# Own values ahead of x1's transposes and the first scores, and a subtraction on GpSimd split around a root

## The chip, the cores and the metric

The kernel runs on one Trainium2 chip, the same program on its 8 cores, each with its own 2 of the 16 sequences. No core talks to another. A core has five engines that run their own queues in program order: TensorE (PE in the profile) multiplies, with PEld for its weight loads, VectorE (DVE), ScalarE (ACT), GpSimd (POOL), and SyncE (SP), which issues the loads. The metric is the device time of the slowest core in microseconds. Lower is better.

## The reference

One post-norm decoder layer in float32 on x (16, 64, 512) with a context of the same shape:

```python
# x: (16, 64, 512), ctx: (16, 64, 512)
x = layernorm(x + autocorrelation(x))                    # FFT, top 6 lags, softmax over them
# attention: 16 query heads, 4 key/value heads, head size 96
hidden = concat([ctx, x], axis=1)                        # 128 keys per sequence
q = x @ Wq.T ; k = hidden @ Wk.T ; v = hidden @ Wv.T
p = softmax(q @ k.T / sqrt(96))
x = layernorm(x + (p @ v) @ Wo.T)
# feed forward, width 1376, weights tiled four times, low rank terms added
x = layernorm(x + ffn(x))
```

Keys and values have two halves: those of the context, and those of the normalised rows x1 themselves. The text calls the latter own keys and own values.

## The kernel before

A core holds its 2 x 64 = 128 rows in one tile. The first part (to about 24 us) computes the autocorrelation by small Fourier matmuls and ends in X1T, the rows before their scaling, transposed. The factor 1/sqrt(variance) is a `root` on GpSimd (L708); from it ScalarE makes a diagonal DG, TensorE turns that into a row (L406), and VectorE multiplies X1T by it to get X1N (L825).

The attention then goes through four groups v = 0 to 3, one per key/value head with its 4 query heads. For each group TensorE computes the queries (`queries`, L250), the scores (`score`, L347), turns the probabilities (`turn_probs`, L356), multiplies them by the values (`attend`, L365) and projects the result (L370). Between these steps other engines work in turn: ScalarE copies the queries from PSUM to QC (L627 and L629; for group 0 VectorE does it), VectorE takes the row maximum (L840), ScalarE the exponentials (L637), VectorE normalises into PX (L848) and copies the turned probabilities (L855). ScalarE also rounds the output weights of each group, WOH (L619). Behind the exponentials of group 0 it copies x1's transposed rows out of PSUM (L647), then the queries of group 1.

The order is written out by hand. Every engine runs its queue in that order, and semaphores make it wait. On TensorE the stretch in question reads: queries of group 0, own keys (L250 with WKV), transposes of x1 (L410), scores of group 0, queries of group 1, own values (`values`, L265 to L267), probabilities of group 0 turned, scores of group 1, context values, queries of group 2. The own keys go to the score step by way of ScalarE (L587, L589).

The values use a split of each float32 operand in a rounded part and a rest: `values` multiplies high by high, high by rest and rest by high, for four chunks, twelve matmuls of 384 columns. High parts: WVH (GpSimd, L716) and X1H (ScalarE, L612). Rests, all on GpSimd: WVL (L721), X1L (L723). GpSimd's queue reads: cast to WVH, root, WVL, X1L, CTXL, and then the rests of the output weights (WOL, L729), one for each group behind ScalarE's WOH.

Of the kernel before, what the change touches and what calls it, by code (L numbers as in the profile page):

```python
# [7 lines left out]
F32 = mybir.dt.float32  # L8
F32R = mybir.dt.float32r
BF16 = mybir.dt.bfloat16  # L10
ALU = mybir.AluOpType
# [61 lines left out]
def decoder_layer(nc, xT, ctxT, wkT, wvT, wqT, woT, w13, w2T, a13, b13, a2, fwd_even, fwd_odd, inverse, consts, eye, out):  # L73
    ctx = ExitStack()
    with ctx:
        def sb(name, shape, dt=F32):
            return ctx.enter_context(nc.sbuf_tensor(name, [P] + shape, dt))
# [4 lines left out]
        def sem(name):  # L82
            return ctx.enter_context(nc.semaphore(name))


        with ExitStack() as first_use:
            WQ, WO, W13, WKV, FT, FOLD, SQ, WVH = (
                first_use.enter_context(nc.sbuf_tensor(name, [P] + shape, dt))
                for name, shape, dt in (("WQ", [KV, KD, G * HD], F32), ("WO", [KV, CH, D], F32), ("W13", [4, 2, FQ], F32),
                                        ("WKV", [2, KD, KV * HD], F32), ("FT", [7, P], F32), ("FOLD", [KD, ROWS], F32),  # L90
                                        ("SQ", [4, ROWS], F32), ("WVH", [R * 4 * FQ], F32R)))
# [8 lines left out]
        X1H, X1L, A2 = sb("X1H", [KD, ROWS], F32R), sb("X1L", [KD, ROWS], F32R), sb("A2", [R, 4, FQ])  # L100
        WVH = WVH[:, 0:KD * KV * HD].rearrange("p (k f) -> p k f", k=KD)

        WVL = sb("WVL", [KD, KV * HD], F32R)
# [6 lines left out]
        WK, WV = WKV[:, 0], WKV[:, 1]  # L110
# [35 lines left out]
        xspec, corr_b, turned, wspec, even_b, odd_b, kproj, kown, vproj, vown = bk[0:2], bk[2:4], [bk[4], bk[3]], [bk[5], bk[0]], bk[2], bk[1], bk[6], bk[5], bk[7], bk[6]  # L146
# [22 lines left out]
        kx_ps, vx_ps, kx_out, vx_out = sem("kx_ps"), sem("vx_ps"), sem("kx_out"), sem("vx_out")  # L169
# [3 lines left out]
        ctx_hi, ctx_lo, wv_hi, wv_lo, x1_hi, x1_lo = sem("ctx_hi"), sem("ctx_lo"), sem("wv_hi"), sem("wv_lo"), sem("x1_hi"), sem("x1_lo")  # L173
# [47 lines left out]
        def _(pe):  # L221
# [22 lines left out]
            def project_t(dst, wts, act, done, chunks=range(CH), pairs_out=None):  # L244

                for m in chunks:
                    for i, k in enumerate((0, 3, 1, 2)):
                        if pairs_out and m == 0 and i % 2 == 0:
                            pe.wait_ge(pairs_out, 1 + i // 2)
                        ins = pe.matmul(dst[:, m * P:(m + 1) * P], wts[:, k, m * P:(m + 1) * P], act[:, k, :],  # L250
                                        start=i == 0, stop=i == KD - 1)
                if m == CH - 1:
                    ins.then_inc(done, 1)
# [8 lines left out]
            def values(dst, hi, lo, done):  # L262

                for k in range(KD):
                    pe.matmul(dst[:, 0:KV * HD], hi[:, k, :], WVH[:, k, :], start=k == 0, stop=False)  # L265
                    pe.matmul(dst[:, 0:KV * HD], hi[:, k, :], WVL[:, k, :], start=False, stop=False)  # L266
                    ins = pe.matmul(dst[:, 0:KV * HD], lo[:, k, :], WVH[:, k, :], start=False, stop=k == KD - 1)  # L267
                ins.then_inc(done, 1)
# [61 lines left out]
            def queries(v):  # L330
                pe.wait_ge(loaded[f"wq{v}"], 16)
                if v >= 2:
                    pe.wait_ge(q_out, v - 1)
                project_t(q_b[v % 2], WQ[:, v], X1N, q_ps)
# [16 lines left out]
            def turn_probs(v):  # L351
                pe.wait_ge(p_normed, v + 1)
                if v >= 1:
                    pe.wait_ge(pt_out, v)
                for u in range(4):
                    ins = pe.transpose(pt_b[:, u * P:(u + 1) * P], PX[:, v % 2, u, :], EYE)  # L356
                ins.then_inc(pt_ps, 1)
# [48 lines left out]
            pe.matmul(rstd_b[:, 0:ROWS], ONES[:], DG[:], start=True, stop=True).then_inc(rstd_ps, 1)  # L406
            project_t(q_b[0], WQ[:, 0], X1T, q_ps, range(2, CH))
            project_t(kown, WK, X1N, kx_ps, range(CH), x1n_out)
            for k in range(KD):
                ins = pe.transpose(x1r_b[:, k * P:(k + 1) * P], X1N[:, k, :], EYE)  # L410
            ins.then_inc(x1r_ps, 1)
            score(0)
            queries(1)
            pe.wait_ge(wv_hi, 1)
            pe.wait_ge(wv_lo, 1)
            pe.wait_ge(x1_hi, 1)
            pe.wait_ge(x1_lo, 1)
            values(vown, X1H, X1L, vx_ps)
            turn_probs(0)
            score(1)  # L420
            pe.wait_ge(ctx_hi, 1)
# [268 lines left out]
        @block.gpsimd  # L690
        def _(pool):
            pool.memset(epsb[:], EPS).then_inc(eps_set, 1)
            pool.wait_ge(eps_set, 1)
            pool.memset(ROOT_WEIGHT[:], float((2.0 / D) ** 0.5)).then_inc(weight_set, 1)
            pool.wait_ge(weight_set, 1)
            pool.memset(ROOT_WEIGHT[0:1, :], float((1.0 / D) ** 0.5)).then_inc(weight_set, 1)
            pool.memset(ONES[:], 1.0).then_inc(ones_set, 1)
            pool.memset(T2[:], 0.0).then_inc(t2_cleared, 1)
            pool.memset(BS[:].bitcast(F32), 0.0).then_inc(bs_cleared, 1)


            pool.wait_ge(xs_copied, 3)
            pool.memset(XS[0:1, 0, 0, :], 1.0).then_inc(edges_set, 1)
            pool.memset(XS[0:1, 0, 1:3, :], 0.0).then_inc(edges_set, 1)

            def root(n):

                pool.tensor_tensor(RSTD[:, n, :], vh[:, n, :], MINUS_HALF, ALU.pow).then_inc(rooted, 1)  # L708

            pool.wait_ge(loaded["b13"], 16)  # L710
            pool.tensor_copy(B13H[:], B13[:]).then_inc(bs_hi, 1)
            pool.wait_ge(bs_hi, 1)
            pool.tensor_tensor(B13L[:], B13[:], B13H[:].bitcast(F32), ALU.subtract).then_inc(bs_lo, 1)
            pool.wait_ge(loaded["wv"], 16)
            pool.wait_ge(prods_done, 2)
            pool.tensor_copy(WVH, WV).then_inc(wv_hi, 1)  # L716
            pool.wait_ge(wv_hi, 1)
            pool.wait_ge(loaded["consts"], 16)
            pool.wait_ge(var_out, 1)
            root(0)  # L720
            pool.tensor_tensor(WVL[:], WV, WVH.bitcast(F32), ALU.subtract).then_inc(wv_lo, 1)  # L721
            pool.wait_ge(x1_hi, 1)
            pool.tensor_tensor(X1L[:], X1N[:], X1H[:].bitcast(F32), ALU.subtract).then_inc(x1_lo, 1)  # L723
            pool.wait_ge(ctx_hi, 1)
            pool.tensor_tensor(CTXL[:], CTX[:], CTXH[:].bitcast(F32), ALU.subtract).then_inc(ctx_lo, 1)

            for v in range(KV):
                pool.wait_ge(wo_hi, v + 1)
                pool.tensor_tensor(WOL[:, v], WO[:, v], WOH[:, v].bitcast(F32), ALU.subtract).then_inc(wo_lo, 1)  # L729
            for i, q in enumerate((slice(0, 1), slice(1, 4))):  # L730
                pool.wait_ge(w13_hi, i + 1)
                pool.tensor_tensor(W13L[:, q], W13[:, q], W13H[:, q].bitcast(F32), ALU.subtract).then_inc(w13_lo, 1)  # L732

            pool.wait_ge(measured, 1)
            root(1)
            pool.memset(HFT[:, 2, :], 0.0).then_inc(hft_cleared, 1)
            pool.wait_ge(h_done, 2)
            pool.tensor_tensor(HS[:], Hb[:, 0, :], Hb[:, 1, :], ALU.add).then_inc(pair_folded, 1)
            pool.wait_ge(measured, 2)
            root(2)  # L740
# [270 lines left out]
```

## Time and profile before

| | us |
|---|---|
| median of 2 runs (80.83 to 81.83) | 81.33 |
| the profiled execution, its own time | 81.17 |
| its span, core 2, the slowest (the cores: 77.3 to 79.4) | 79.4 |
| TensorE matmul busy | 69.2 |
| TensorE weight loads busy | 60.1 |
| VectorE busy | 43.1 |
| ScalarE busy | 39.9 |
| GpSimd busy | 34.4 |

The span runs from the first to the last instruction of a core; the own time is 1.8 us longer. Busy times of engines overlap, so they don't add up. A busy share near 1 in a stretch says that the engine sets the pace there; the time lines then tell what it waits for where it stands. Records of successive matmuls overlap too: the time that one takes from the engine is the distance between two starts.

### The profile page before, as it was taken

Reading aid. Unit: us, or ns where it says so; the run is one execution under the profiler, and the core shown is the slowest. Engines: PE = TensorE matmul, PEld = TensorE weight load, DVE = VectorE, ACT = ScalarE, POOL = GpSimd, SP = SyncE. Lnnn points to the kernel's source line nnn. Section 1 sums busy time; section 2 is a strip of 40 time slices with the busy share of each in tenths; the row PEclk is TensorE's granted clock in tenths of the full one; section 3 lists DMA queues with packets and bytes.
Section 4 is the critical chain, followed back from the end, with each engine's and each line's share of the span. In section 5 each row is a group of like instructions: output and inputs, shape, how many; then the busy total and the mean of one; then the engine's idle time right before and its main releaser. Section 6 shows DMA issues by size and latency. Waiting matters only on the chain.

```text
span 79.4 us, 1324 instructions; the slowest of 8 cores (77.3 to 79.4 us)
## 1 busy us (share of the span) xinstructions
PE 69.2 (87%) x469; PEld 60.1 (76%) x469; DVE 43.1 (54%) x113; ACT 39.9 (50%) x107; POOL 34.4 (43%) x29
## 2 busy tenths in 40 slices
PE   3999459888899999999998999999999999999600
PEld 1368159778899989999987969888986899996300
DVE  1130793255306703433407997999968753796550
ACT  6147391104029389999749779995002435431000
POOL 6800200033459974939700972999960030400020
PEclk9999975999999999999999999999999999999999
DMA  1789999999999999999799940000000000000003
GB/s 10 236 145 240 276 344 319 301 328 316 334 322 381 324 378 324 358 320 246 256 275 197 183 143 0 0 0 0 0 8 0 0 0 0 0 8 0 0 0 132
DMA packets 3858, 13.31 MB, mean 168 GB/s; under 512 B 908, under 2 KB 1932, under 8 KB 3596
## 3 DMA queue, kind: packets, MB, share of 16 engines
q1 hardware_dynamic: 3708, 13.09, 55.0%
q10 hardware_dynamic: 144, 0.13, 0.5%
q8 instruction: 4, 0.07, 0.3%
q14 instruction: 2, 0.02, 0.1%
HBM read 12.83 MB, written 0.26 MB: 165 GB/s over the span
## 4 chain that ended last, share of the span: by engine, by line
PE 59%; issue 12%; DMA 9%; DVE 8%; SPq 3%; ACT 3%; POOL 1%; POOLq 1%; DVEq 1%
PE bank L250 14%; PE bank L370 11%; DMA WKV<-in_wkT 9%; PE bank L258 5%; PE bank L347 5%; PE bank L475 3%; SPq L189 3%; PE bank L365 2%; PE bank L356 2%; PE bank L273 2%; PE bank L266 2%; PE bank L265 2%; PE bank L267 2%; PE bank L228 1%; PE bank L313 1%
## 5 line engine op out<-in xcount | busy, mean ns | idle before, releaser
L729 POOL TENSOR_TENSOR WOL<-WO,WOH 128x1536 fp32r<-128x1536 f32 x4 | 13.9, 3476 | 9.5 <-ACT WOH L619 9.5
L250 PE MATMUL bank<-XT,WQ 128*128 128x128 f32 x72 | 8.5, 275 | 0.0
L250 PEld LDWEIGHTS bank<-XT,WQ 128*128 128x128 f32 x72 | 8.3, 192 | 0.0
L708 POOL TENSOR_TENSOR RSTD<-vh,CONSTS 128x1 f32<-128x1 f32 x3 | 1.7, 556 | 14.0 <-DVE vh L765 11.9
L258 PE MATMUL bank<-CTX,WKV 128*128 128x128 f32 x24 | 4.9, 374 | 2.0 <-DMA WKV<-in_wkT 2.0
L273 PE MATMUL bank<-BUSY 128*128 128x512 bf16 x17 | 5.5, 476 | 1.2 <-DVE BUSY L772 1.2
L258 PEld LDWEIGHTS bank<-CTX,WKV 128*128 128x128 f32 x24 | 4.5, 286 | 2.5 <-issue 2.5
L370 PE MATMUL bank<-WOH,OTH 128*128 128x256 f32 x24 | 6.3, 298 | 0.0
L732 POOL TENSOR_TENSOR W13L<-W,WKVR 128x688 fp32r<-128x688 f32 (+1 forms) x2 | 6.3, 3156 | 0.0
L619 ACT ACTIVATE WOH<-WO 128x1536 fp32r<-128x1536 f32 x4 | 5.9, 1485 | 0.1
L370 PE MATMUL bank<-WOL,OTH 128*128 128x256 f32 x24 | 5.9, 280 | 0.0
L637 ACT ACTIVATE bank<-bank,nb 128x128 f32<-128x128 f32 x16 | 5.4, 338 | 0.7 <-DVE nb L840 0.6
L370 PE MATMUL bank<-WOH,OTL 128*128 128x256 f32 x24 | 5.4, 286 | 0.0
L347 PE MATMUL bank<-KC,QC 96*128 96x128 f32 x32 | 4.4, 282 | 0.6 <-ACT QC L629 0.4
L347 PEld LDWEIGHTS bank<-KC,QC 96*128 96x128 f32 x32 | 3.9, 191 | 1.2 <-issue 1.2
L840 DVE TENSOR_REDUCE nb<-bank 128x4 f32<-128x512 f32 x4 | 2.8, 692 | 3.6 <-PE bank L347 3.6
L370 PEld LDWEIGHTS bank<-WOH,OTH 128*128 128x128 f32 x24 | 4.2, 188 | 0.3 <-issue 0.2
L273 PEld LDWEIGHTS bank<-BUSY 128*128 128x128 bf16 x17 | 1.8, 115 | 3.3 <-issue 1.4
L370 PEld LDWEIGHTS bank<-WOL,OTH 128*128 128x128 f32 x24 | 4.2, 188 | 0.0
L365 PE MATMUL bank<-PT,VB 128*96 128x256 f32 x16 | 4.2, 384 | 0.0
L370 PEld LDWEIGHTS bank<-WOH,OTL 128*128 128x128 f32 x24 | 3.9, 188 | 0.2 <-DVE OTL L880 0.2
L671 ACT ACTIVATE XN<-ROWSB,m 128x512 f32<-128x512 f32 x1 | 0.7, 724 | 6.5 <-DVE m L911 6.5
(194 smaller groups left out, 170.6 us busy)
## 6 DMA issues: line engine op xcount, KB each, us to landing
WQ<-in_wqT SPq DMA_DIRECT2D x4, 768.0 KB, 13.3
WO<-in_woT SPq DMA_DIRECT2D x4, 768.0 KB, 20.5
W<-in_w SPq DMA_DIRECT2D x1, 1376.0 KB, 10.1
A<-in_a SPq DMA_DIRECT2D x1, 1376.0 KB, 10.0
WKV<-in_wkT SPq DMA_DIRECT2D x1, 768.0 KB, 7.1
WKV<-in_wvT SPq DMA_DIRECT2D x1, 768.0 KB, 11.9
W<-in_w2T SPq DMA_DIRECT2D x1, 768.0 KB, 12.1
XT<-in_xT SPq DMA_DIRECT2D x1, 256.0 KB, 3.0
```

The lines of the kernel that those rows point to most:

```text
L189: sp.dma_start(dst, src).then_inc(loaded[name], 16)
L250: ins = pe.matmul(dst[:, m * P:(m + 1) * P], wts[:, k, m * P:(m + 1) * P], act[:, k, :], start=i == 0, stop=i == KD - 1)
L258: ins = pe.matmul(kproj[:, m * P:(m + 1) * P], WK[:, j, m * P:(m + 1) * P], CTX[:, j, :], start=j == 0, stop=j == KD - 1)
L273: pe.matmul(dst[:], BUSY[:, 0:P], BUSY[:], start=True, stop=True)
L347: ins = pe.matmul(s_b[v % 2][:, u * P:(u + 1) * P], q, KC[0:HD, v, 2 * b:2 * b + 2].rearrange("p a b -> p (a b)"), start=True, stop=True)
L365: ins = pe.matmul(pv_b[v][0:HD, b * 2 * P:(b + 1) * 2 * P], VB[:, b, v * HD:(v + 1) * HD], PT[:, v % 2, 2 * b:2 * b + 2, :].rearrange("p a ...
L370: return pe.matmul(wo_acc[n][:, 0:HALF], heads[:, v % 2, m, :], wts[:, v, m, n * HALF:(n + 1) * HALF], start=start, stop=stop)
L619: act.activation(WOH[:, v], WO[:, v], ACT.Copy).then_inc(wo_hi, 1)
L637: ins = act.activation(s_b[v % 2][:, u * P:(u + 1) * P], s_b[v % 2][:, u * P:(u + 1) * P], ACT.Exp, bias=nb[:, v % 2, u:u + 1], accum_out= ...
L729: pool.tensor_tensor(WOL[:, v], WO[:, v], WOH[:, v].bitcast(F32), ALU.subtract).then_inc(wo_lo, 1)
L732: pool.tensor_tensor(W13L[:, q], W13[:, q], W13H[:, q].bitcast(F32), ALU.subtract).then_inc(w13_lo, 1)
L840: dve.tensor_reduce(nb[:, v % 2, :], s_b[v % 2][:].rearrange("p (u k) -> p u k", u=4), AX.X, ALU.max, negate=True).then_inc(max_ready, 1)
```

## The change

On TensorE the twelve matmuls of own values, with the waits in front of them, go from behind the queries of group 1 to directly behind the own keys, ahead of x1's transposes and the scores of group 0. On GpSimd the subtraction that makes WVL is cut in two: chunks 0 and 1 go ahead of the root, chunks 2 and 3 stay behind it. Own values wait for both, so the wait on `wv_lo` is for 2. Nothing is added to what is computed.

```diff
--- before.py
+++ after.py
@@ -406,16 +406,16 @@
             pe.matmul(rstd_b[:, 0:ROWS], ONES[:], DG[:], start=True, stop=True).then_inc(rstd_ps, 1)
             project_t(q_b[0], WQ[:, 0], X1T, q_ps, range(2, CH))
             project_t(kown, WK, X1N, kx_ps, range(CH), x1n_out)
+            pe.wait_ge(wv_hi, 1)
+            pe.wait_ge(wv_lo, 2)
+            pe.wait_ge(x1_hi, 1)
+            pe.wait_ge(x1_lo, 1)
+            values(vown, X1H, X1L, vx_ps)
             for k in range(KD):
                 ins = pe.transpose(x1r_b[:, k * P:(k + 1) * P], X1N[:, k, :], EYE)
             ins.then_inc(x1r_ps, 1)
             score(0)
             queries(1)
-            pe.wait_ge(wv_hi, 1)
-            pe.wait_ge(wv_lo, 1)
-            pe.wait_ge(x1_hi, 1)
-            pe.wait_ge(x1_lo, 1)
-            values(vown, X1H, X1L, vx_ps)
             turn_probs(0)
             score(1)
             pe.wait_ge(ctx_hi, 1)
@@ -715,10 +715,11 @@
             pool.wait_ge(prods_done, 2)
             pool.tensor_copy(WVH, WV).then_inc(wv_hi, 1)
             pool.wait_ge(wv_hi, 1)
+            pool.tensor_tensor(WVL[:, 0:2], WV[:, 0:2], WVH[:, 0:2].bitcast(F32), ALU.subtract).then_inc(wv_lo, 1)
             pool.wait_ge(loaded["consts"], 16)
             pool.wait_ge(var_out, 1)
             root(0)
-            pool.tensor_tensor(WVL[:], WV, WVH.bitcast(F32), ALU.subtract).then_inc(wv_lo, 1)
+            pool.tensor_tensor(WVL[:, 2:4], WV[:, 2:4], WVH[:, 2:4].bitcast(F32), ALU.subtract).then_inc(wv_lo, 1)
             pool.wait_ge(x1_hi, 1)
             pool.tensor_tensor(X1L[:], X1N[:], X1H[:].bitcast(F32), ALU.subtract).then_inc(x1_lo, 1)
             pool.wait_ge(ctx_hi, 1)
```

TensorE's queue around the first scores (XT is the buffer of X1N, XT,WKV are own keys, XT,WQ queries of group 1):

```order
-L410 MATMUL bank<-EYE,XT 128x128 x4
-L347 MATMUL bank<-KC,QC 128x128 x4
-L250 MATMUL bank<-XT,WQ 128x128 x12
 L265 MATMUL bank<-WVH,X1H 128x384
 L266 MATMUL bank<-WVL,X1H 128x384
...
 L267 MATMUL bank<-WVH,X1L 128x384
+L415 MATMUL bank<-EYE,XT 128x128 x4
+L347 MATMUL bank<-KC,QC 128x128 x4
+L250 MATMUL bank<-XT,WQ 128x128 x12
 L356 MATMUL bank<-EYE,PX 128x128 x4
 L347 MATMUL bank<-KC,QC 128x128 x4
```

The twelve products L265 to L267 now stand ahead of the transposes, the first scores and the queries of group 1; behind those queries come at once the turned probabilities (L356) and the second scores.

GpSimd's queue around the root, before:

```order
L716 CAST WVH<-WKV 128x1536 [waits prods_done,in_wv]
L708 TENSOR_TENSOR RSTD<-vh,CONSTS 128x1 [waits var_out,in_consts,wv_hi]
L721 TENSOR_TENSOR WVL<-WKV,WVH 128x1536
L723 TENSOR_TENSOR X1L<-XT,X1H 128x512 [waits x1_hi]
```

and as changed:

```order
L716 CAST WVH<-WKV 128x1536 [waits prods_done,in_wv]
L718 TENSOR_TENSOR WVL<-WKV,WVH 128x768 [waits wv_hi]
L708 TENSOR_TENSOR RSTD<-vh,CONSTS 128x1 [waits var_out,in_consts]
L722 TENSOR_TENSOR WVL<-WKV,WVH 128x768
L724 TENSOR_TENSOR X1L<-XT,X1H 128x512 [waits x1_hi]
```

One half of the subtraction stands between the cast and the root, the other where the whole stood.

## Rows read from the trace of the kernel before

**Rows 1.** The page, core 2: busy us (share of the span) and instructions of each engine.

```profile
PE 69.2 (87%) x469; PEld 60.1 (76%) x469; DVE 43.1 (54%) x113; ACT 39.9 (50%) x107; POOL 34.4 (43%) x29
```

**Rows 2.** Time line, TensorE, core 2: start us, us, engine, line, what, [idle before <- releaser].

```profile
27.82 0.60 PE L410 MATMUL bank<-EYE,XT 128*128 128x128 f32 x4
...
28.60 1.13 PE L347 MATMUL bank<-KC,QC 96*128 96x128 f32 x8 [0.18 <-issue]
...
29.57 2.84 PE L250 MATMUL bank<-XT,WQ 128*128 128x128 f32 x24
...
32.17 0.42 PE L265 MATMUL bank<-WVH,X1H 128*128 128x384 f32 x1
...
34.37 0.60 PE L356 MATMUL bank<-EYE,PX 128*128 128x128 f32 x4
...
34.80 1.06 PE L347 MATMUL bank<-KC,QC 96*128 96x128 f32 x8
...
35.61 0.42 PE L265 MATMUL bank<-WVH,CTXH 128*128 128x384 f32 x1
...
42.31 1.13 PE L347 MATMUL bank<-KC,QC 96*128 96x128 f32 x8 [0.38 <-ACT QC L629]
```

**Rows 3.** Time line, ScalarE, core 2; columns as above.

```profile
25.30 0.63 ACT L612 ACTIVATE X1H<-XT 128x512 fp32r<-128x512 f32 x1
...
28.02 0.49 ACT L587 ACTIVATE KC<-bank 96x384 f32<-96x384 f32 x1 [1.57 <-PE bank L250]
...
29.39 1.48 ACT L619 ACTIVATE WOH<-WO 128x1536 fp32r<-128x1536 f32 x1
...
30.90 0.34 ACT L637 ACTIVATE bank<-bank,nb 128x128 f32<-128x128 f32 x1
...
32.76 0.55 ACT L627 ACTIVATE QC<-bank 96x192 f32<-96x192 f32 x2
...
40.67 0.54 ACT L627 ACTIVATE QC<-bank 96x192 f32<-96x192 f32 x2 [1.37 <-PE bank L250]
41.23 0.83 ACT L629 ACTIVATE QC<-bank 32x128 f32<-32x128 f32 x3
```

**Rows 4.** Time line, VectorE, core 2.

```profile
29.77 0.69 DVE L840 TENSOR_REDUCE nb<-bank 128x4 f32<-128x512 f32 x1 [2.46 <-PE bank L347]
...
32.65 0.69 DVE L848 TENSOR_TENSOR PX<-bank,rc 128x512 f32<-128x512 f32 x1
```

**Rows 5.** Time line, GpSimd, core 2.

```profile
22.81 0.56 POOL L708 TENSOR_TENSOR RSTD<-vh,CONSTS 128x1 f32<-128x1 f32 x1 [2.12 <-ACT vh L605]
23.33 3.46 POOL L721 TENSOR_TENSOR WVL<-WKV,WVH 128x1536 fp32r<-128x1536 f32 x1
26.74 1.28 POOL L723 TENSOR_TENSOR X1L<-XT,X1H 128x512 fp32r<-128x512 f32 x1
```

**Rows 6.** Time line, GpSimd, core 4.

```profile
21.33 0.56 POOL L708 TENSOR_TENSOR RSTD<-vh,CONSTS 128x1 f32<-128x1 f32 x1 [1.75 <-ACT vh L605]
```

**Rows 7.** Time lines of VectorE and GpSimd, core 2, where both work.

```profile
17.39 0.63 DVE L814 TENSOR_TENSOR PR<-PP 128x256 f32<-128x256 f32 x1
...
18.66 0.42 DVE L814 TENSOR_TENSOR PR<-PP 128x256 f32<-128x256 f32 x1
...
24.51 0.75 DVE L825 TENSOR_TENSOR XT<-X1T,bank 128x256 f32<-128x256 f32 x2 [3.37 <-PE bank L406]
...
17.38 0.37 POOL L713 TENSOR_TENSOR B13L<-B,B13H 128x86 fp32r<-128x86 f32 x1
```

**Rows 8.** Cores 2 and 5: time line TensorE; busy time by window, PEclk is granted clock.

```profile
10.81 3.87 PE L258 MATMUL bank<-CTX,WKV 128*128 128x128 f32 x18 [1.99 <-DMA WKV<-in_wkT]
...
12.00:16.00 4.00, 3.75 (x23) 3.51 (x23) 0.99 (x3) 0.63 (x3) 0.00 (x0) 0.72 0.97 313
...
10.74 2.25 PE L258 MATMUL bank<-CTX,WKV 128*128 128x128 f32 x18 [1.63 <-DMA WKV<-in_wkT]
...
12.00:16.00 4.00, 3.68 (x29) 3.20 (x28) 2.23 (x6) 0.92 (x3) 0.00 (x0) 1.00 0.94 308
```

## The prediction, made before the changed kernel had run

> **What bounds the kernel now.** I read the page first, then the time lines of the engines from 24 to 43 us on core 2, the slowest core and the one on the page, then those of cores 4 and 5. The page says that TensorE matmuls fill 87% of the span [rows 1]. So a step that is only moved on TensorE costs nothing by itself. What counts is which other engine's work was hidden behind it, and which will be hidden now. I use starts to starts on TensorE as its pace, since its records overlap. The time line gives three of them [rows 2]: twelve products of own values (L265 to L267) from 32.17 to 34.37, 2.20 us; the queries of group 1 (L250) from 29.57 to 32.17, 2.60 us; four transposes from 34.37 to 34.80, 0.43 us. A score step that waits for nothing takes 34.80 to 35.61, 0.81 us. A score step whose operand came late takes 28.60 to 29.57, 0.97 us: its weight load and first fill are no longer hidden.
>
> **What the order of before hides.** The own keys end on TensorE and the transposes of x1 start at 27.82 [rows 2]. With no wait the first scores would start 0.43 us later, at 28.25. They start at 28.60, because ScalarE copies the own keys out from 28.02 to 28.51 [rows 3]. So 0.35 us of stall and 0.16 us of fill, 0.51 us in all, are lost there now. Behind that step stand two long paths on other engines, both covered by the 2.20 us of own values:
> - **Queries to second scores.** ScalarE copies out the queries of a group in 1.39 us: the two L627 and three L629 of group 2 run from 40.67 to 42.06 [rows 3], and group 1's begin at 32.76. The second scores need them. From the end of such a copy, 41.23 + 0.83 = 42.06, to the first score product at 42.31 pass 0.25 us [rows 2, 3].
> - **First scores to first probabilities.** The last score product ends at 28.60 + 1.14 = 29.73 [rows 2]; the maximum on VectorE follows at 29.77 and takes 0.69 [rows 4]; the exponentials start only at 30.90, since WOH (L619) holds ScalarE until 30.87 [rows 3]; PX ends at 32.65 + 0.69 = 33.34 [rows 4], 2.44 us after the exponentials began. TensorE asks for PX at 34.37, a full microsecond later.
>
> **GpSimd's part.** The subtraction of 1536 columns takes 3.46 us, that of 512 columns 1.28 [rows 5]; the straight line through both gives 0.19 + 0.00213 per column, so 768 columns take 1.83. GpSimd stood idle for 2.12 us before the root at 22.81 [rows 5], so from 20.69. With 0.1 us for the hand-over from the cast (a guess on the high side; the maximum above follows its product by 0.04) the first half ends at 20.79 + 1.83 = 22.62, and the root stays at 22.81. The second half runs from 23.33 to about 25.1 where the whole ran to 26.74. X1L waits for X1H, which ScalarE ends at 25.30 + 0.63 = 25.93 [rows 3], so X1L runs from 26.0 to 27.3 in place of 26.74 to 28.02 [rows 5]. Its reader now asks at 27.82: the moved products start without a wait, with 0.5 us to spare. That is what the split buys. Without it X1L would end at 28.02 and TensorE would stand for 0.2 us or a little more. Nothing behind on GpSimd gains, since WOL waits for ScalarE's WOH at 30.87 in either order. Cost on the path: 0. On core 4 the gap before the root was only 1.75 us [rows 6]; there the first half ends 0.1 + 1.83 - 1.75 = 0.18 us late, less the 0.05 by which neighbours overlap (23.33 + 3.46 is 26.79, and X1L starts at 26.74), and its root slips by 0.13.
>
> **VectorE beside it.** The two adds that make X1T now have a GpSimd subtraction beside them for part of their time, which before does not show. Bounds: the multiplies for X1N, of the same size and with one operand in PSUM, took 0.75 us for two beside WVL on GpSimd [rows 7], 0.375 each: 0. The sum PR, both operands in SBUF, took 0.63 us when B13L ran beside it and 0.42 when GpSimd stood idle [rows 7]: 0.2 for each add, 0.4 in all. I take 0, by the nearest row, that with the PSUM operand.
> The Trainium skill, "SBUF — State Buffer", section "SBUF: two separate sides", says that VectorE and GpSimd lock a shared port pair against each other for a whole instruction when the VectorE operation has two SBUF inputs. By that rule the adds, one operand in PSUM, are free, and the sum would keep its 0; the slow PR row is what the rule describes, the X1N row what it leaves out.
>
> **The change step by step on TensorE, core 2.** Each line is a start:
> - Own values 27.82, where the transposes stood. End of pace 30.02.
> - Transposes of x1 30.02 to 30.45. Nobody near waits for their copy.
> - First scores 30.45 to 31.26: own keys have been out since 28.51, so they wait for nothing. Here the 0.51 us come back.
> - Queries 1, 31.26 to 33.86; last product ends at 31.26 + 2.84 = 34.10 [rows 2].
> - The first scores end at 31.42; maximum 31.46 to 32.15; exponentials at 32.18 (ScalarE is free, WOH was done at 30.87); PX at 32.18 + 2.44 = 34.62. The first transposes of probabilities start at 34.68, TensorE having stood since 33.86: **0.82 us of stall** where there was none. They end at 35.11.
> - ScalarE: exponentials from 32.18, then the copy of x1, then the queries' copy at 32.18 + (32.76 - 30.90) = 34.04 at the earliest. The queries are there at 34.10, so it runs 34.14 to 35.53. The second scores start at 35.53 + 0.25 = 35.78. TensorE stands **0.67 us more**, and the step takes 0.97 instead of 0.81.
> - Context values therefore start at 36.75, where they started at 35.61 [rows 2]: **+1.14 us**. As a sum: stalls 0.82 + 0.67 = 1.49, fill 0.16, less 0.51 won back, gives 1.14.
> The two stalls are not independent. If the probabilities came at once, the second scores would still wait until 35.78 for the queries' copy. That path alone sets the 1.14.
>
> **Where it goes from there.** From context values on, each wait of TensorE is on work that TensorE itself released (the next one, 0.38 us at 42.31, is again for ScalarE's copy of queries that TensorE had just made [rows 2]). No wait on a DMA or another fixed time stands there, so nothing gives the 1.14 back. The load of a2 is issued by SyncE behind context values and moves with them; it is needed only in the feed-forward part, far behind.
>
> The sum: 81.17 us for this execution + 1.14 = **82.3 us**. The execution of 81.17 lies 0.16 under the median of the runs, 81.33, and within their 80.83 to 81.83.
>
> **The rivals.**
> - **The clock falls in the new stalls** (slower by more than 2%). On core 2 a gap of 1.99 us ahead of the context keys was followed by a granted clock of 0.72 in 12 to 16 us, the 1.2 GHz level for part of it; on core 5 the gap was 1.63 and the clock stayed at 1.00, the 2.4 GHz level [rows 8]. The same 18 products took 3.87 us there and 2.25 here [rows 8]: 1.6 us. If the stalls, 0.82 and 0.67 with four transposes between, let it fall, the time is 82.3 + 1.6 = 83.9. Against it: each is half the gap that did nothing on core 5. It decides from a drop of the granted clock at 34 to 37 us. Chance 0.06.
> - The Trainium skill, "TensorE: Matmul & The Clock Gate", section "A second HAM failure mode: psum-queue depth-cycling", tells of a kernel whose short pauses between groups of matmuls, frequent ones, were enough to let the clock swing. By that rule this rival would come and the time be 83.9. The trace so far speaks against it: the pauses of 0.18 and 0.38 us [rows 2] and the 1.63 [rows 8] left the clock alone, hence the small chance.
> - **The root is held up** by the first half of WVL, or the X1T adds by GpSimd. The price runs from 0.13 (core 4) to 0.13 + 0.4 = 0.53, all of it on the path through root, DG and X1N: 82.4 to 82.8. For it: a spare of only 0.2 us on core 2. Chance 0.12.
> - **Not slower: the copies keep up.** If TensorE did not stand at the second scores, only the 0.51 us at the first scores would be left: 81.17 - 0.51 = 80.7. It needs the queries' copy in the 0.43 us of four transposes, where its rows say 1.39, or a later stall that swallows the 1.14, and I see none. I keep it since a stall summed from several hand-overs can be off. Chance 0.08, and as much again for part of it.
> - Forecast: chance 0.66. That the order is not the one written can't be: the queue is in program order.
>
> **Numbers.** Within the forecast I allow 0.3 us for the steps and 0.5 for the spread of runs. The range reaches down to 81.2, half way to the not-slower rival, and up to 83.4, past the held-up root; the fallen clock and the full 80.7 are left out. Two per cent is about what a measurement of this kernel can tell, 1.6 us. Faster by more: 0.02, as even the best rival gives 0.5. Slower by more, above some 82.9: the clock 0.06, part of the held-up root 0.04, and 0.06 for a forecast that comes out high; 0.16. Within: 0.82.
>
> **What will show it.** Own values starting straight behind the own keys; first scores without idle time before them; idle time before L356 of about 0.8 us by PX and before the second scores of about 0.65 us by L629; context values 1.1 us later against the start of the own keys; GpSimd's root not later against vh. Granted clock 1.00 from 24 to 60 us. I am wrong if the second scores follow with no idle time, if X1L comes behind the own keys' end, or if the distance from context values to the end of the span shrinks.

## The result, and the profile after

The ratio of the changed kernel to the one before is **1.0173, 95% interval 1.0091 to 1.0255**: some 1.4 us slower, between 0.7 and 2.1, beside a median of 81.6 us over 10 runs of before. Times of disturbed executions, in which the cores of a die ran at a lower clock, are left out of that ratio, which so rests on three runs of the changed kernel (82.47, 82.71 and 83.10 us); with them the median of its 11 runs is 83.71. Applied to the 81.17 us from which the forecast was made, the ratio gives 82.6; forecast were 82.3, range 81.2 to 83.4.

The page of the changed kernel, core 7, answers to [rows 1]: busy times hardly moved and the span grew.

```profile
span 81.9 us, 1325 instructions; the slowest of 8 cores (78.3 to 81.9 us)
...
PE 70.1 (86%) x469; PEld 61.0 (74%) x469; DVE 42.9 (52%) x113; ACT 40.2 (49%) x107; POOL 34.6 (42%) x30
```

This execution took 84.85 us. Its core 7 is the slowest because it reached the own keys late, at 26.59 us where core 2 of before was there at 25.14: its granted clock was 0.86 up to 24 us, that of core 2 of before 0.93. That part lies ahead of the moved products and differs from core to core. So I compare distances from the start of the own keys. TensorE's time line on core 7 (start us, us, engine, line, what, [idle before <- releaser]), against [rows 2]:

```profile
26.59 2.84 PE L250 MATMUL bank<-XT,WKV 128*128 128x128 f32 x24
29.19 0.42 PE L265 MATMUL bank<-WVH,X1H 128*128 128x384 f32 x1
...
31.36 0.60 PE L415 MATMUL bank<-EYE,XT 128*128 128x128 f32 x4
31.80 1.06 PE L347 MATMUL bank<-KC,QC 96*128 96x128 f32 x8
32.69 2.84 PE L250 MATMUL bank<-XT,WQ 128*128 128x128 f32 x24
36.12 0.66 PE L356 MATMUL bank<-EYE,PX 128*128 128x128 f32 x4 [0.59 <-DVE PX L849]
37.22 1.13 PE L347 MATMUL bank<-KC,QC 96*128 96x128 f32 x8 [0.44 <-ACT QC L629]
38.11 0.42 PE L265 MATMUL bank<-WVH,CTXH 128*128 128x384 f32 x1
...
44.80 1.13 PE L347 MATMUL bank<-KC,QC 96*128 96x128 f32 x8 [0.38 <-ACT QC L629]
```

The own values follow the own keys and the first scores follow the transposes without idle time. Then come two waits that were not there: for PX and for ScalarE's copy of the queries (L629). The queries of group 1 start at 32.69 and would hand over 2.60 later, at 35.29; the turned probabilities start at 36.12, 0.83 us late. From own keys to context values it is 11.52 us, where core 2 of before has 35.61 - 25.14 = 10.47. All eight cores agree: 10.45 to 10.48 before, 11.51 to 11.53 after. **The loss there is 1.05 us.** From context values to the end of the span: 43.79 us on core 7 after, 43.79 on core 2 before. Nothing was given back or added.

ScalarE and VectorE on core 7 show both paths, against [rows 3, 4]:

```profile
33.62 0.34 ACT L637 ACTIVATE bank<-bank,nb 128x128 f32<-128x128 f32 x1 [1.28 <-DVE nb L841]
...
35.01 0.61 ACT L647 ACTIVATE ROWSB<-bank 128x512 f32<-128x512 f32 x1
35.57 0.55 ACT L627 ACTIVATE QC<-bank 96x192 f32<-96x192 f32 x2
36.13 0.84 ACT L629 ACTIVATE QC<-bank 32x128 f32<-32x128 f32 x3
```

```profile
32.89 0.69 DVE L841 TENSOR_REDUCE nb<-bank 128x4 f32<-128x512 f32 x1 [4.12 <-PE bank L347]
...
35.38 0.69 DVE L849 TENSOR_TENSOR PX<-bank,rc 128x512 f32<-128x512 f32 x1
```

The queries' copy ends at 36.97 and the second scores start 0.25 later. The exponentials now wait for the maximum (1.28 us of idle time), where before WOH held them.

The queries' copy stands behind two things here, and they come almost together. The queries themselves are complete at 32.69 + 2.84 = 35.53. ScalarE, busy with the exponentials and x1's copy (L647), could have begun at 33.62 + 1.86 = 35.48, by the distance that [rows 3] show when nothing else is waited for (30.90 to 32.76). It began at 35.57. Had the queries been there at once, the second scores would have come only some 0.1 us earlier.

GpSimd on core 7, against [rows 5]:

```profile
22.25 1.81 POOL L718 TENSOR_TENSOR WVL<-WKV,WVH 128x768 fp32r<-128x768 f32 x1
24.26 0.56 POOL L708 TENSOR_TENSOR RSTD<-vh,CONSTS 128x1 f32<-128x1 f32 x1 [0.20 <-ACT vh L605]
24.78 1.81 POOL L722 TENSOR_TENSOR WVL<-WKV,WVH 128x768 fp32r<-128x768 f32 x1
27.48 1.28 POOL L724 TENSOR_TENSOR X1L<-XT,X1H 128x512 fp32r<-128x512 f32 x1 [0.88 <-ACT X1H L612]
```

X1L ends at 28.76, 0.43 us ahead of its reader. The root still had 0.20 us to spare here. On core 5 of the same execution it had none:

```profile
17.36 1.46 POOL L716 CAST WVH<-WKV 128x1536 fp32r<-128x1536 f32 x1
...
18.90 1.81 POOL L718 TENSOR_TENSOR WVL<-WKV,WVH 128x768 fp32r<-128x768 f32 x1
20.66 0.56 POOL L708 TENSOR_TENSOR RSTD<-vh,CONSTS 128x1 f32<-128x1 f32 x1
```

There the distance from the first use of X1T (L250) to the own keys is 4.27 us, against 4.15 to 4.16 on the other seven cores and 4.18 to 4.19 in the kernel before.

VectorE's two adds for X1T took 0.42 and 0.41 us on core 7, as before:

```profile
21.87 0.42 DVE L820 TENSOR_TENSOR X1T<-GS,bank 128x256 f32<-128x256 f32 x1 [1.31 <-PE bank L318]
22.21 0.41 DVE L821 TENSOR_TENSOR X1T<-GS,bank 128x256 f32<-128x256 f32 x1
```

The second one ran beside the first half of WVL from 22.25 on, the case that the profile of before did not hold.

The clock: busy time of the engines, then granted clock, DMA share and GB/s, on core 7 from 24 to 60 us.

```profile
24.00:60.00 36.00, 34.36 (x262) 31.73 (x262) 21.00 (x53) 26.82 (x72) 23.63 (x11) 1.00 0.56 184
```

It stayed at 1.00, the 2.4 GHz level, through both new waits, as it is on core 2 of before in the same stretch.

### The profile page after: what moved, and what is told of

Its sections match the earlier page's. It is cut to its first block, busy times and chain, and to the rows that moved or that the text cites. A ratio compares the mean times of both kernels' runs of the same rounds, so it can differ in the third digit from the quotient of the medians.

```text
span 81.9 us, 1325 instructions; the slowest of 8 cores (78.3 to 81.9 us)
## 1 busy us (share of the span) xinstructions
PE 70.1 (86%) x469; PEld 61.0 (74%) x469; DVE 42.9 (52%) x113; ACT 40.2 (49%) x107; POOL 34.6 (42%) x30
## 4 chain that ended last, share of the span: by engine, by line
PE 42%; DVE 18%; issue 14%; DMA 10%; ACT 6%; SPq 3%; POOL 1%; POOLq 1%; DVEq 1%
PE bank L250 10%; DMA WKV<-in_wkT 10%; PE bank L258 6%; PE bank L347 5%; DVE OTL L881 4%; PE bank L475 3%; SPq L189 3%; DVE PT L856 2%; DVE OTH L872 2%; ACT QC L629 2%; DVE OTL L879 2%; PE bank L228 2%; PE bank L273 2%; ACT bank L637 2%; DVE nb L841 2%
## 5 line engine op out<-in xcount | busy, mean ns | idle before, releaser
L250 PE MATMUL bank<-XT,WQ 128*128 128x128 f32 x72 | 8.5, 275 | 0.0
L250 PEld LDWEIGHTS bank<-XT,WQ 128*128 128x128 f32 x72 | 8.3, 192 | 0.0
```

## The experiments

My theory: own values stood behind the queries of group 1 and hid there ScalarE's copy of these queries and the last of the path to the probabilities; moved ahead, they hide only the keys' copy, which needs far less. The rivals: the probabilities' path alone sets the loss; GpSimd's split holds something up; the loss grows with how much is moved. Distances are from the start of the own keys on TensorE; the time lines shown are those of the slowest core of each execution, ranges are over its eight cores.

### The two parts apart

`e1_split_only`: GpSimd split as in the change, TensorE's order of before.

```diff
 # against the kernel before
             pool.wait_ge(wv_hi, 1)
+            pool.tensor_tensor(WVL[:, 0:2], WV[:, 0:2], WVH[:, 0:2].bitcast(F32), ALU.subtract).then_inc(wv_lo, 1)
...
-            pool.tensor_tensor(WVL[:], WV, WVH.bitcast(F32), ALU.subtract).then_inc(wv_lo, 1)
+            pool.tensor_tensor(WVL[:, 2:4], WV[:, 2:4], WVH[:, 2:4].bitcast(F32), ALU.subtract).then_inc(wv_lo, 1)
```

> Measure: the distance on TensorE from the start of the own keys to the start of the context values, 10.46 us before and 11.52 in the changed kernel on every core. Theory (the moved products uncovered ScalarE's copy of the queries of group 1 and the probabilities of group 0; GpSimd's split costs nothing): with the split alone and TensorE's order of before the distance stays 10.46, within 0.05, the first adds of X1T to own keys stay within 0.05 too, time as before within 0.3 us. Rival (the split itself holds up the root or VectorE's adds): the own keys start 0.1 to 0.5 us later behind the start of X1T's use, time up by that.

TensorE, core 3:

```profile
26.66 2.84 PE L250 MATMUL bank<-XT,WKV 128*128 128x128 f32 x24
...
37.14 0.42 PE L265 MATMUL bank<-WVH,CTXH 128*128 128x384 f32 x1
```

The distance is 10.48 us here, 10.45 to 10.49 over the cores. The whole 1.05 us belongs to TensorE's order. From the first use of X1T to the own keys it is 4.15 us on seven cores and 4.28 on core 5, where the root was late. The runs gave a ratio of 1.0057 (1.0011 to 1.0102), more than I had expected; a repeat follows below.

`e2_move_only`: the changed order, one subtraction behind the root.

```diff
 # against the changed kernel
-            pe.wait_ge(wv_lo, 2)
+            pe.wait_ge(wv_lo, 1)
...
-            pool.tensor_tensor(WVL[:, 0:2], WV[:, 0:2], WVH[:, 0:2].bitcast(F32), ALU.subtract).then_inc(wv_lo, 1)
...
-            pool.tensor_tensor(WVL[:, 2:4], WV[:, 2:4], WVH[:, 2:4].bitcast(F32), ALU.subtract).then_inc(wv_lo, 1)
+            pool.tensor_tensor(WVL[:], WV, WVH.bitcast(F32), ALU.subtract).then_inc(wv_lo, 1)
```

> Theory: without the split X1L ends about 0.3 us behind the end of the own keys, so TensorE stands some 0.4 to 0.5 us before the own values, and everything behind them moves: distance 11.9 to 12.05, time 0.4 to 0.5 us above the changed kernel, about 1.5 above before. Rival (a wait ahead of the own values is swallowed by the stalls at the turned probabilities and the second scores): distance 11.52 as changed.

TensorE, then GpSimd, core 4:

```profile
26.32 2.84 PE L250 MATMUL bank<-XT,WKV 128*128 128x128 f32 x24
29.34 0.41 PE L265 MATMUL bank<-WVH,X1H 128*128 128x384 f32 x1 [0.18 <-POOL X1L L723]
```

```profile
27.93 1.26 POOL L723 TENSOR_TENSOR X1L<-XT,X1H 128x512 fp32r<-128x512 f32 x1
```

Own values start 3.02 us behind the own keys in place of 2.60, context values at 11.92 to 11.96. The split is worth 0.42 us to the new order, and the later waits do not swallow it. X1L ends at 29.19, 0.27 us behind the 2.60 after which the own keys hand over, and the first product starts 0.15 later still. The ratio was 1.0341 (1.0159 to 1.0522) from four runs, 2.8 us where the distances give 1.5; its interval reaches down to 1.3.

### How much is moved, and where it goes

`e3_one_chunk` and `e4_three_chunks` leave three chunks or one of the own values behind the queries; `values` now takes the chunks and reports only behind the last of them.

```diff
 # against the changed kernel; 3 in place of 1 in e4
-            values(vown, X1H, X1L, vx_ps)
+            values(vown, X1H, X1L, vx_ps, range(1))
...
             queries(1)
+            values(vown, X1H, X1L, vx_ps, range(1, KD))
             turn_probs(0)
```

> One chunk of own values (3 of 12 products) behind the own keys, three chunks behind the queries of group 1. Theory: 0.54 us of products cover the wait for the keys' copy, 1.6 us stay behind the queries and cover most of ScalarE's 1.39 us copy and all of the probabilities' path: no idle time before the turned probabilities, at most 0.1 before the second scores, distance 10.15, 0.3 us less than before. Rival (the loss comes with the place of the first scores behind own values at all, by the probabilities' path): the loss goes with the number of chunks, a quarter of 1.06, distance 10.7.

> Three chunks ahead, one behind the queries of group 1. Theory: first scores start at 30.0 on core 2's scale of before, the queries' copy ends at 35.1, second scores at 35.3, distance 11.0 to 11.1 with 0.3 to 0.4 us idle before the turned probabilities and 0.5 to 0.7 before the second scores. Rival of a linear loss: 11.25.

TensorE in e3, core 0:

```profile
33.75 0.42 PE L265 MATMUL bank<-WVH,X1H 128*128 128x384 f32 x1
...
35.42 0.60 PE L357 MATMUL bank<-EYE,PX 128*128 128x128 f32 x4
35.89 1.13 PE L348 MATMUL bank<-KC,QC 96*128 96x128 f32 x8
36.77 0.42 PE L265 MATMUL bank<-WVH,CTXH 128*128 128x384 f32 x1
```

No idle time is noted at any of these steps, but the starts show a trace of it: 0.47 us from the turned probabilities to the second scores and 0.88 for these, where [rows 2] have 0.43 and 0.81. Its own keys start at 26.60, so the distance is 10.17, **0.3 us less than before**; with three chunks it is 10.98 to 11.02. In order of the number of chunks moved, 0, 1, 3 and 4, the distances are 10.47, 10.17, 11.0 and 11.52: not a line, first a gain and then the loss. Two chunks were not run. In e4 the waits before the turned probabilities and the second scores came out thus, core 0:

```profile
34.40 0.66 PE L357 MATMUL bank<-EYE,PX 128*128 128x128 f32 x4
35.50 1.13 PE L348 MATMUL bank<-KC,QC 96*128 96x128 f32 x8 [0.45 <-ACT QC L631]
```

The last product of own values in front of L357 starts at 34.01 and would hand over 0.17 later, so the wait for PX was 0.2 us (I had expected 0.3 to 0.4), and that for the queries' copy 1.10 - 0.43 = 0.67. Times: e3 0.9943 (0.984 to 1.0047), within noise of before; the four runs of e4 gave no ratio.

`e5_behind_scores`: all twelve products behind the first scores, but ahead of the queries.

```diff
 # against the changed kernel
-            values(vown, X1H, X1L, vx_ps)
...
             score(0)
+            values(vown, X1H, X1L, vx_ps)
             queries(1)
```

> Own values between the first scores and the queries of group 1: own keys, transposes, first scores, own values, queries 1. Distances from the start of the own keys. Theory (ScalarE's copy of the queries is the path that sets the second scores, and needs own values BEHIND those queries as cover): no idle time before the turned probabilities, whose path is covered again, but about 1.5 us idle before the second scores, which start at 11.15, context values at 12.0 (before 10.46, changed 11.52), time 1.5 us above before. Rival (the probabilities of group 0 set the loss): with that path covered the loss is gone, context values at 10.5 to 10.7.

TensorE, then ScalarE, core 0 (own keys at 24.96):

```profile
34.19 0.60 PE L356 MATMUL bank<-EYE,PX 128*128 128x128 f32 x4
36.03 1.13 PE L347 MATMUL bank<-KC,QC 96*128 96x128 f32 x8 [1.25 <-ACT QC L629]
36.92 0.42 PE L265 MATMUL bank<-WVH,CTXH 128*128 128x384 f32 x1
```

```profile
34.38 0.55 ACT L627 ACTIVATE QC<-bank 96x192 f32<-96x192 f32 x2 [1.66 <-PE bank L250]
```

This parts the two paths. The probabilities are ready, no idle time stands before L356, ScalarE stands free for 1.66 us until the queries come, and yet the second scores wait for its copy (36.03 - 34.19 - 0.43 = 1.41 us) and the context values come at 11.96. So the path from the queries through their copy is enough for a loss, and the rival by which the probabilities alone set it falls. It does not follow that in the changed kernel the probabilities' path was without effect: there ScalarE, behind its exponentials, came free only 0.1 us before the queries. Ratio 1.0170 (1.0088 to 1.0252), for a distance that grew by 1.5 us.

`e7_context_cover`: the changed kernel with the context values where the own values had been.

```diff
 # against the changed kernel
             queries(1)
+            pe.wait_ge(ctx_hi, 1)
+            pe.wait_ge(ctx_lo, 1)
+            values(vproj, CTXH, CTXL, vc_ps)
             turn_probs(0)
             score(1)
-            pe.wait_ge(ctx_hi, 1)
-            pe.wait_ge(ctx_lo, 1)
-            values(vproj, CTXH, CTXL, vc_ps)
```

> The changed kernel with the context values moved ahead of the turned probabilities of group 0, so that 2.2 us of products lie behind the queries of group 1 again. Theory: both idle times (0.58 before the turned probabilities, 0.45 before the second scores) go; second scores at 11.3, but ScalarE then copies the context values only behind the exponentials of group 1, so the first attend waits about 1 us and the third scores start at 17.4 (before 17.17, changed 18.21); time about 0.2 us above before, 0.8 below the changed kernel. Rival (the loss lies in the moved products themselves, as weights or PSUM bank): third scores stay near 18.2.

TensorE, core 4 (own keys at 25.02):

```profile
35.92 0.60 PE L356 MATMUL bank<-EYE,PX 128*128 128x128 f32 x4
36.36 1.06 PE L347 MATMUL bank<-KC,QC 96*128 96x128 f32 x8
40.89 1.07 PE L365 MATMUL bank<-PT,VB 128*96 128x256 f32 x4 [0.79 <-issue]
...
42.46 1.13 PE L347 MATMUL bank<-KC,QC 96*128 96x128 f32 x8
```

Both new waits are gone, with the moved products still where the change put them. What is late next is the first attend, 0.79 us, as foreseen; the third scores come at 17.44. Ratio 1.0036 (1.0015 to 1.0057): the cover, not the moved products, was the matter.

### A version that is faster than both

`e6_chunk_and_turn`: one chunk ahead as in e3, and x1's transposes put before the third scores, where TensorE waits 0.38 us in [rows 2] and in every kernel above but e7.

```diff
 # against e3_one_chunk
-            for k in range(KD):
-                ins = pe.transpose(x1r_b[:, k * P:(k + 1) * P], X1N[:, k, :], EYE)
-            ins.then_inc(x1r_ps, 1)
             score(0)
...
             turn_probs(1)
+            for k in range(KD):
+                ins = pe.transpose(x1r_b[:, k * P:(k + 1) * P], X1N[:, k, :], EYE)
+            ins.then_inc(x1r_ps, 1)
             score(2)
...
-            act.wait_ge(x1r_ps, 1)
-            act.activation(ROWSB[:], x1r_b[:], ACT.Copy).then_inc(x1r_out, 1)
...
                 round_out(v)
+                if v == 2:
+                    act.wait_ge(x1r_ps, 1)
+                    act.activation(ROWSB[:], x1r_b[:], ACT.Copy).then_inc(x1r_out, 1)
```

> One chunk of own values behind the own keys as in e3_one_chunk, and x1's transposes moved from before the first scores to before the third scores (v = 2), where TensorE idles 0.38 us in every kernel so far; ScalarE's copy of them goes behind its rounding of group 2's output weights. Theory: first scores at 3.46 (they wait for the keys' copy), second scores at 9.1, context values at 9.9, third scores at 16.6 (before 17.17), own keys to end of span 53.7 (before 54.3, one chunk alone 54.0), time 0.6 us below before. Rival (the transposes only fill one wait by making another): third scores at 17.0 to 17.2, end as before.

Over the cores context values came at 9.93 to 9.97, third scores at 16.65 to 16.75, and own keys to the end of the span took 53.7 to 54.0 us. The edit moves x1's copy on ScalarE too: the queries' copy now starts 7.31 us behind the own keys, where e3 has 7.62 (both by the time lines of ScalarE), so the faint wait of e3 before the second scores went with it. What each of the two brought was not parted. Its twelve runs gave no ratio; their plain median was 81.40 beside 81.43 of before, which shows no gain. So the same kernel was run again, as `e10_chunk_and_turn_again`. In `e9_root_first` GpSimd moreover does nothing ahead of the root:

```diff
 # against e6_chunk_and_turn
-            pool.tensor_tensor(WVL[:, 0:2], WV[:, 0:2], WVH[:, 0:2].bitcast(F32), ALU.subtract).then_inc(wv_lo, 1)
...
             root(0)
-            pool.tensor_tensor(WVL[:, 2:4], WV[:, 2:4], WVH[:, 2:4].bitcast(F32), ALU.subtract).then_inc(wv_lo, 1)
+            pool.tensor_tensor(WVL[:, 0:2], WV[:, 0:2], WVH[:, 0:2].bitcast(F32), ALU.subtract).then_inc(wv_lo, 1)
             pool.wait_ge(x1_hi, 1)
             pool.tensor_tensor(X1L[:], X1N[:], X1H[:].bitcast(F32), ALU.subtract).then_inc(x1_lo, 1)
+            pool.tensor_tensor(WVL[:, 2:4], WV[:, 2:4], WVH[:, 2:4].bitcast(F32), ALU.subtract).then_inc(wv_lo, 1)
...
-            pe.wait_ge(wv_lo, 2)
+            pe.wait_ge(wv_lo, 1)
             values(vown, X1H, X1L, vx_ps, range(1))
...
+            pe.wait_ge(wv_lo, 2)
             values(vown, X1H, X1L, vx_ps, range(1, KD))
```

> As e6_chunk_and_turn (one chunk of own values behind the own keys, x1's transposes before the third scores), but GpSimd does the root first, then half of WVL, X1L, the other half: nothing stands ahead of the root. Theory: in the split kernels the root came late on some cores, where the load of b13 and so the cast of WVH are late: from the first use of X1T to the own keys 4.27 to 4.72 us in place of 4.15. Here this distance is 4.18 on every core, own keys to the end of the span 53.8 as in e6, and time 0 to 0.3 us below e6, 0.5 to 0.8 below before. Rival (X1L now ends too late for the chunk): idle time before or within the first chunk of own values, context values later than 9.96 behind the start of the own keys.

> e6_chunk_and_turn once more, beside e9 on one chip. Theory: 0.5 us below before, at most 0.3 above e9. Rival (the gain seen in the distances is given back by the held-up root): no faster than before.

TensorE in e9, core 3:

```profile
24.65 2.84 PE L250 MATMUL bank<-XT,WKV 128*128 128x128 f32 x24
27.25 0.42 PE L265 MATMUL bank<-WVH,X1H 128*128 128x384 f32 x1
...
28.12 1.13 PE L348 MATMUL bank<-KC,QC 96*128 96x128 f32 x8
...
40.78 0.60 PE L430 MATMUL bank<-EYE,XT 128*128 128x128 f32 x4
41.33 1.13 PE L348 MATMUL bank<-KC,QC 96*128 96x128 f32 x8
```

The first scores wait a little for the keys' copy again (three products end near 27.8), the transposes fill the wait before the third scores. Times, on one chip: **e9 0.9921 (0.988 to 0.9962), e10 (the e6 kernel) 0.9909 (0.9874 to 0.9945)**, both some 0.7 us under before, with both intervals below 1, though the gain is less than the 2% that the prediction took as about what a measurement can tell. The distance from X1T's first use to the own keys is 4.18 to 4.19 on all cores of e9, as in before, but e9 is no faster than e10: their intervals lie over each other. X1L was in time in both.

### The split once more, and the changed kernel once more

> The split alone once more: its runs came out 0.57% (0.46 us) above before, though own keys to the end of the span took what it did before. Theory (a held-up root on some cores, the rest chance): 0.1 to 0.5 us above before, with first use of X1T to own keys above 4.18 on one to three of the eight cores. Rival (chance alone): within 0.1 us of before.

The ratio was 1.0006 (0.9963 to 1.005), so the 0.57% of the first time did not repeat. The trace still shows the held-up root, on core 0 worst of all; ScalarE's vh, then GpSimd:

```profile
20.36 0.17 ACT L605 ACTIVATE vh<-bank 128x1 f32<-128x1 f32 x1 [2.44 <-PE bank L324]
```

```profile
17.35 0.26 POOL L711 CAST B13H<-B 128x86 fp32r<-128x86 f32 x1 [8.33 <-DMA B<-in_b]
...
19.54 1.80 POOL L718 TENSOR_TENSOR WVL<-WKV,WVH 128x768 fp32r<-128x768 f32 x1
21.31 0.56 POOL L708 TENSOR_TENSOR RSTD<-vh,CONSTS 128x1 f32<-128x1 f32 x1
```

vh is there at 20.53, and the root starts at 21.31, 0.6 us later than it could (elsewhere 0.14 to 0.17 behind vh). In the ten executions whose GpSimd order has a half ahead of the root, 21 of 80 cores show the distance at 4.27 us or more, up to 4.78; of the 24 cores of before, e2 and e9 none. None of the 21 was the slowest of its execution: they are cores whose TensorE was early for their loads, and they had that lead to lose.

> The changed kernel as it is, on the chip of these runs. Theory: 1.05 us above before, distances as in its first profile (own keys to context values 11.52, to third scores 18.2, to the end 55.3). Rival: part of the 1.4 us by which the runs differ lies ahead of the own keys or behind the span, and the distances then differ here.

The ratio was 1.0189 (1.0135 to 1.0242), with distances of 11.51 to 11.58 and 55.25 to 55.40 to the end, 54.2 to 54.4 before. In the runs that the ratios count, the median span over all cores went from 78.0 to 79.0 us, by 1.0; for e5 by 1.6, for e7 by 0.15, near what their distances say (1.5 and 0.3). The slowest core, which is what the time measures, went from a median of 79.6 to 80.8, by 1.2 (its mean by 1.4), from only three runs.

## Why the prediction was right, and where its steps were off

- **The mechanism and the size**: held. Forecast +1.14 us by the step sum, measured 1.05 in the trace on each core, and 1.4 (0.7 to 2.1) in the runs. Of the 0.4 us between trace and runs, one run makes 0.3: it took 83.10 us with a slowest span of 80.3, 2.8 us outside it, where the two others have 1.8 and 1.9 and before has 1.8. In e8 no run does that, and its 0.4 us are not explained: e8's interval, 1.1 to 2.0 us, starts just above the trace's number, and the split alone accounts for none of it by its second timing. Chance in the slowest of eight cores would do it, but that is argued, not shown.
- **Each wait**: 0.82 us before the turned probabilities forecast, 0.83 measured; turned probabilities to second scores 1.10 in both. That the queries' copy alone sets the sum says too much: e5 shows that it suffices, but in the changed kernel the exponentials, held by the maximum, freed ScalarE only 0.1 us before the queries came (the prediction itself had 34.04 against 34.10). By these rows either path alone would have brought nearly the whole loss; no run took the exponentials' part away to show it.
- **Two small terms had the wrong size and cancelled in part.** The first scores took 0.89 us of pace in place of 0.81, and the second 0.89 in place of 0.97: a late operand adds 0.08 and queries behind the step in place of 384-column products another 0.08 (0.81, 0.89, 0.89 and 0.97 in the four cases), and I took the first value from a row followed by 384-column products and the second from one followed by queries. The own keys handed over after 2.60 us, not 2.68, since their successor was no transpose, and own values took 2.17, not 2.20. Together 0.09 less.
- **GpSimd**: half a subtraction 1.81 us against 1.83; X1L ready 0.43 ahead against 0.5; e2 measures what the split saves as 0.42, where I had said 0.2 or a little more. I had taken X1L's end against a hand-over of the own keys 0.08 us too late, and left out the 0.15 from that end to the first product.
- **The held-up root, a rival, is real but was sized from one execution.** Its delay reaches 0.6 us where I took 0.13 from the gap on core 4 [rows 6]: in the trace of e11 the half starts late since the cast of WVH follows the landing of b13, which differs between executions. It cost no measurable time, as it struck only cores that had a lead.
- **VectorE's adds** stayed at their 0.42 and 0.41 beside GpSimd. So the nearest row [rows 7] was the right one to take, and the trace agrees with the rule of the Trainium skill, "SBUF — State Buffer", "SBUF: two separate sides", by which two SBUF inputs make the VectorE operation and GpSimd shut each other out: the adds have only one.
- **The clock** did not fall in waits of 0.83 and 0.67 us. What the Trainium skill, "TensorE: Matmul & The Clock Gate", "A second HAM failure mode: psum-queue depth-cycling", tells of short pauses that make the clock swing did not come about here: the granted clock was 1.00 from 24 to 60 us.
- **Not slower**: fell, since no later wait swallowed anything; 43.79 us from context values to the end in both.
- The chances: a loss under 2% had 0.82; the ratio lies there, though its interval reaches over 2%.
- **Two slips in the numbers**: the last score product ends at 28.60 + 1.13, not 1.14, and 81.2 is not half way from 82.3 to 80.7 (that is 81.5). Neither changes the forecast.

## What to carry to other kernels

On a busy engine ask of each block what it hides for others, not only what it waits for. A block of 2.2 us moved to cover a wait of 0.5 uncovered paths that then made TensorE wait 1.5: move only as much as the first wait needs (3 of 12 products gained, 12 lost), and look for waits further on that can take loose work, as the transposes did. Work put ahead of a short step on an in-order queue needs its margin checked on every core and over several executions, since loads land at other times in each.

## What the runs showed that I had not expected

From own keys on, the eight cores and all executions of a kernel agree within 0.1 us on distances of 10 us and within some 0.3 us to the end of the span, while the time to reach the own keys varies from 22.6 to 26.7 us. Distances inside one execution can settle a change of 0.3 us that the runs can't. And one score step of 8 products costs 0.81 or 0.89 us without any idle time, by whether 384-column products or queries stand behind it.
